# Scores, keys and queries of a fused attention kernel computed from 32-row strips in fp32, in groups

### What is the reference?

```python
def wmsa(x, wqkv, bqkv, wp, bp, n_heads, mask=None):      # twice, the second with shifted windows and a mask
    q, k, v = split(x @ wqkv + bqkv)
    attn = jnp.einsum('bwhnd,bwhmd->bwhnm', q, k) * scale
    if mask is not None:
        attn = attn + mask[None]
    attn = jax.nn.softmax(attn, axis=-1)
    return merge(jnp.einsum('bwhnm,bwhmd->bwhnd', attn, v)) @ wp + bp

# linear attention, on normalised tokens x
q = jax.nn.elu(x @ wq_w.T + wq_b) + 1.0                    # 32 channels -> 512 features
k = jax.nn.elu(x @ wk_w.T + wk_b) + 1.0
kv_cos = jnp.einsum('bshx,bshz->bhxz', k * cos, v)
kv_sin = jnp.einsum('bshx,bshz->bhxz', k * sin, v)
qkv = jnp.einsum('bshx,bhxz->bshz', q * cos, kv_cos) + jnp.einsum('bshx,bhxz->bshz', q * sin, kv_sin)
o = qkv / (q_cos . sum(k_cos) + q_sin . sum(k_sin) + 1e-05)
```

### What was edited?

The scores take only the 32 rows of their own quarter from a query operand that is kept once, and two units (neighbouring quarters, two banks) are issued together. The masks are added from the same strips. Keys and queries are one fp32 product of 32 rows each, issued in groups of up to three, each from another strip into another bank; the steps that use them come one group later. The linear bias is folded into the weights at setup through the last channel, which is set to one. The split into bf16 parts and its DMAs are gone. `AFTER` has new values for the shorter list of linear steps. `pr` has four slots instead of three and `kf` seven instead of four; ScalarE and VectorE walk the same groups in loops.

```diff
+KEY_BATCHES = [range(a, min(a + 3, KEYS)) for a in range(0, KEYS, 3)]
+QUERY_BATCHES = [range(a, min(a + 3, BLOCKS)) for a in range(0, BLOCKS, 3)]
+KF_SLOTS = 7
+
+
+def key_pairs(b):
+
+    done = (lambda n: min(3 * n, KEYS) // 2)
+    return range(done(b - 1), done(b)) if b > 0 else range(0)
+
+
+def query_chunks(b):
+
+    done = (lambda n: min(3 * n, BLOCKS) // GROUPS)
+    return range(done(b - 1), done(b)) if b > 0 else range(0)
...
-AFTER = (3, 1, 0, 1, 2, 1, 0, 1, 0, 3, 1, 0, 2, 2, 2, 2, 2, 0, 2, 4, 2, 1, 1, 2, 0, 3, 5, 1, 0, 1, 1, 3, 1, 0, 2, 2, 1,
...
+AFTER = (2, 0, 2, 2, 0, 1, 0, 1, 0, 1, 1, 0, 1, 0, 1, 0, 1, 0, 1, 0, 1, 0, 0, 1, 1, 2, 1, 0, 1, 0, 1, 1, 1, 0, 1, 0,
+         1, 1, 0, 1, 0, 0, 2, 2, 4, 4, 4, 0, 2, 0, 0, 1, 0, 1, 0, 0, 1, 0, 1, 1, 2, 2, 1, 4, 1, 1, 2, 1, 3, 2, 2, 2,
+         1, 3, 2, 1, 1, 0, 0, 2, 2, 0, 1, 4, 4, 6, 1, 2, 3, 3, 0, 0, 0)
...
-        qs = sb("qs", [128, 2, GROUPS, HALF])
+        qs = sb("qs", [128, 2, HALF])
...
-        hs = qs[:, 0, :, :]
+        hs = sb("hs", [128, GROUPS, HALF])
...
+        lxk = sb("lxk", [128, QTOK])
...
-            def place_split(n):
-
-                sp.wait_ge(split_ready, nth(n, 2, 1))
-                for g in range(GROUPS):
-                    for to, slot, part in SPLIT_SLOTS:
-                        dst = xsa if to == "a" else xsb
-                        sp.dma_start(dst[32 * slot:32 * slot + 32, g, :], lxparts[32 * g:32 * g + 32, part, :]).then_inc(split_placed[g], 16)
-
             def place_copies(n):
...
+            for k in range(2):
+                mm(wbank[k][:, :], fold_w[:, :], w_raw[:, k, :], stop=False)
+                last = mm(wbank[k][:, :], fold_b[:, :], bias_raw[:, k, :], start=False)
...
+            def scores_of_pair(n, t, j, u):
+
+                v, banks, last = u // GROUPS, [w_claim(pe, n, ("s", t, j, u + i)) for i in range(2)], [None, None]
+                for pp in range(2):
+                    todo = []
+                    for i in range(2):
+                        g = u % GROUPS + i
+                        rows = slice(32 * g, 32 * g + 32)
+                        for m in range(2):
+                            wc = 4 * v + 2 * pp + m
+                            dst = banks[i][64 * m:64 * m + WTOK, pp * HEADS * WTOK:(pp + 1) * HEADS * WTOK]
+                            low, right = g == GROUPS - 1 and j == 1, wc == WCOLS - 1
+                            cut = t == 1 and (low or right)
+                            last[i] = mm(dst, qs[rows, j, wc * WTOK:(wc + 1) * WTOK], kbd[rows, j, wc, :, :], stop=not cut)
+                            if cut:
+                                todo.append((i, dst, rows, {(True, False): 0, (False, True): 1, (True, True): 2}[(low, right)]))
+                    for i, dst, rows, kindno in todo:
+                        last[i] = mm(dst, C("maskq")[rows, kindno * WTOK:(kindno + 1) * WTOK],
+                                     C("maskk")[rows, kindno * HEADS * WTOK:(kindno + 1) * HEADS * WTOK], start=False)
+                for i in range(2):
+                    last[i].then_inc(w_fill(("s", t, j, u + i)), 1)
+
...
                 elif kind == "key":
-                    k = s[1]
-                    if k < KEYS:
-
-                        g, c = k // TILES, k % TILES
-                        bank = l_claim(pe, n, ("zk", k))
-                        if c == 0:
-                            pe.wait_ge(split_placed[g], 16 * len(SPLIT_SLOTS) * (n + 1))
-                        mm(bank[0:TILE, :], xsa[:, g, c * TILE:(c + 1) * TILE], wsa[:, 0, :], stop=False)
-                        mm(bank[0:TILE, :], xsb[:, g, c * TILE:(c + 1) * TILE], wsb[:, 0, :], start=False).then_inc(l_fill(("zk", k)), 1)
-                    if k >= 3 and k % 2 == 1:
-
-                        k -= 3
-                        bank = l_claim(pe, n, ("g",)) if k == 0 else lbank[lplace[("g",)][0]]
-                        if k == 0:
+                    if s[1] < len(KEY_BATCHES):
+
+                        for k in KEY_BATCHES[s[1]]:
+                            r, c = slice(32 * (k % GROUPS), 32 * (k % GROUPS) + 32), k // GROUPS
+                            bank = l_claim(pe, n, ("zk", k))
+                            mm(bank[0:TILE, :], lxk[r, c * TILE:(c + 1) * TILE], wkq[r, 0, :]).then_inc(l_fill(("zk", k)), 1)
+                    for p in key_pairs(s[1]):
+
+                        bank = l_claim(pe, n, ("g",)) if p == 0 else lbank[lplace[("g",)][0]]
+                        if p == 0:
                             pe.wait_ge(xs_ready, nth(n, 2, 1))
-                        pe.wait_ge(k_ready, nth(n, KEYS, k + 1))
+                        pe.wait_ge(k_ready, nth(n, KEYS, 2 * p + 1))
                         for odd in range(2):
-                            g, c = (k + odd) // TILES, (k + odd) % TILES
-                            last = mm(bank[64 * odd:64 * odd + 64, :], xs[:, c * GROUPS + g, :, :].rearrange("p i d -> p (i d)"), kf[:, (k + odd) % 4, :],
-                                      start=k == 0, stop=k == KEYS - 2)
-                        if k == KEYS - 2:
+                            k = 2 * p + odd
+                            last = mm(bank[64 * odd:64 * odd + 64, :], xs[:, k, :, :].rearrange("p i d -> p (i d)"), kf[:, k % KF_SLOTS, :],
+                                      start=p == 0, stop=p == KEYS // 2 - 1)
+                        if p == KEYS // 2 - 1:
                             last.then_inc(l_fill(("g",)), 1)
...
-                    _, j, u = s
-                    if u < BLOCKS:
-                        c, g = u // GROUPS, u % GROUPS
-                        tokens, features = slice(j * HALF, (j + 1) * HALF), slice(c * 128, (c + 1) * 128)
-                        bank = l_claim(pe, n, ("zq", j, u))
-                        mm(bank[:, 0:HALF], wsa[:, 1, features], xsa[:, g, tokens], stop=False)
-                        mm(bank[:, 0:HALF], wsb[:, 1, features], xsb[:, g, tokens], start=False).then_inc(l_fill(("zq", j, u)), 1)
-                    if u > GROUPS and u % GROUPS == 1:
-
-                        c = u // GROUPS - 1
+                    _, j, b = s
+                    if b < len(QUERY_BATCHES):
+                        for u in QUERY_BATCHES[b]:
+                            c, r = u // GROUPS, slice(32 * (u % GROUPS), 32 * (u % GROUPS) + 32)
+                            bank = l_claim(pe, n, ("zq", j, u))
+                            mm(bank[:, 0:HALF], wkq[r, 1, c * 128:(c + 1) * 128], lxk[r, j * HALF:(j + 1) * HALF])\
+                                .then_inc(l_fill(("zq", j, u)), 1)
+                    for c in query_chunks(b):
+
                         if c == 0:
                             pe.wait_ge(kb_ready, nth(n, 1, 0))
                         bank = l_claim(pe, n, ("d", j)) if c == 0 else lbank[lplace[("d", j)][0]]
-                        pe.wait_ge(q_ready, nth(n, 2 * BLOCKS, j * BLOCKS + u - 2))
+                        pe.wait_ge(q_ready, nth(n, 2 * BLOCKS, j * BLOCKS + c * GROUPS + GROUPS - 1))
...
-                    for g in range(GROUPS):
-                        last = nc.scalar.activation(qs[:, j, g, :], bank[:, 0:HALF], ACT.Identity, bias=qbias[:, t, g:g + 1],
-                                                    scale=C("qscale")[:, g:g + 1])
-                    last.then_inc(qs_ready, 1)
+                    nc.scalar.activation(qs[:, j, :], bank[:, 0:HALF], ACT.Identity, bias=qbias[:, t, 0:1], scale=DH ** -0.5).then_inc(qs_ready, 1)
...
-                    V.tensor_tensor(lxh[:, j * HALF:(j + 1) * HALF], bank[:, 0:HALF], lrs[:, j, :], ALU.mult).then_inc(lxh_ready, 1)
-                elif kind == "parts":
-
-                    j = s[1]
-                    tokens = slice(j * HALF, (j + 1) * HALF)
-                    high, middle, low = (lxparts[:, i, tokens] for i in range(PARTS))
-                    rest = lrs[:, j, :]
-                    dve.wait_ge(lxh_ready, nth(n, 4, j))
-                    V.tensor_copy(high, lxh[:, tokens]).then_inc(split_step, 1)
-                    dve.wait_ge(split_step, nth(n, 6, 3 * j))
-                    V.tensor_tensor(rest, lxh[:, tokens], high, ALU.subtract).then_inc(split_step, 1)
-                    dve.wait_ge(split_step, nth(n, 6, 3 * j + 1))
-                    V.tensor_copy(middle, rest).then_inc(split_step, 1)
-                    dve.wait_ge(split_step, nth(n, 6, 3 * j + 2))
-                    V.tensor_tensor(low, rest, middle, ALU.subtract).then_inc(split_ready, 1)
+                    if moe:
+                        V.tensor_tensor(lxh[:, j * HALF:(j + 1) * HALF], bank[:, 0:HALF], lrs[:, j, :], ALU.mult).then_inc(lxh_ready, 1)
+                    else:
+
+                        xk = lxk[:, j * HALF:(j + 1) * HALF]
+                        V.tensor_tensor(xk, bank[:, 0:HALF], lrs[:, j, :], ALU.mult).then_inc(scaled, 1)
+                        dve.wait_ge(scaled, nth(n, 2, j))
```

(141 more changed lines are left out.)

6 lines of the change are left out of this document (2 added, 4 removed).

### Where does the old version spend its time?

One profiled execution on the slowest core, in us unless ns is written; L12 is line 12 of the kernel. 1 busy time (PEld: TensorE's weight loads), 2 busy tenths in 40 slices (PEclk: granted clock), 3 DMA queues, 4 the chain that ended last, 5 costly groups with the idle time before them and its releaser, 6 DMA issues.

```text
span 7109.1 us, 137202 instructions
## 1 busy us (share of the span) xinstructions
PE 6392.3 (90%) x57524; PEld 3371.2 (47%) x57524; DVE 4673.5 (66%) x9656; ACT 3723.4 (52%) x7105; POOL 411.7 (6%) x164
## 2 busy tenths in 40 slices
PE   6989999999899999999988998999999989999896
PEld 4444444444444444444444444444444444444442
DVE  4666667666666666666666766666666667666665
ACT  3555555555555555455555555555555455555553
POOL 0000000000000000000000000000000000000000
PEclk9999999999999999999999999999999999999998
DMA  1000000000000000000000000000000000000000
GB/s 45 8 22 22 21 15 14 15 22 22 19 13 13 22 22 22 12 11 22 22 22 16 16 13 22 22 21 11 12 22 22 22 15 17 13 22 22 18 11 21
DMA packets 93089, 131.08 MB, mean 18 GB/s; under 512 B 22080, under 2 KB 75456, under 8 KB 91968
## 3 DMA queue, kind: packets, MB, share of 16 engines
q1 hardware_dynamic: 92480, 122.30, 6.8%
HBM read 19.45 MB, written 12.85 MB: 5 GB/s over the span
## 4 chain that ended last, share of the span: by engine, by line
PE 71%; DVE 18%; ACT 6%; issue 2%; SPq 1%; DMA 1%; DVEq 0%; ACTq 0%
PE lbank L586 35%; PE wbank L586 30%; PE wbank L696 6%; DVE vbd L1138 2%; SPq L553 1%; DVE qf L1230 1%; ACT pts L944 1%; DVE pr L1151 1%; DVE qf L1240 1%; ACT ex L981 1%; DVE mx L1149 1%; DMA xsb<-lxparts 1%; DVE qf L1266 1%; ACT xw L916 1%; DVE lxh L1173 1%
## 5 line engine op out<-in xcount | busy, mean ns | idle before, releaser
L944 ACT ACTIVATE pts<-wbank 98x392 f32<-98x392 f32 x1024 | 506.8, 495 | 791.8 <-PE wbank L696 782.4
L586 PE MATMUL wbank<-kbd,qs 128*49 128x196 f32 x8192 | 896.8, 343 | 17.0 <-DVE pr L1151 16.7
L941 ACT ACTIVATE pr<-pr 113x392 f32<-113x392 f32 x1024 | 539.6, 527 | 558.3 <-DVE pr L1151 555.0
L1240 DVE TENSOR_TENSOR qf<-qf,lbank 128x392 f32<-128x392 f32 x1024 | 535.0, 559 | 402.2 <-PE lbank L586 385.5
L1149 DVE TENSOR_REDUCE mx<-wbank 113x8 f32<-113x392 f32 x1024 | 574.9, 561 | 318.9 <-PE wbank L586 303.6
L1216 DVE SCALAR_TENSOR_TENSOR kf<-ex,lbank 112x512 f32<-112x512 f32 x896 | 578.3, 684 | 254.1 <-ACT ex L974 250.8
L1023 POOL TENSOR_TENSOR kbd<-ks,cst 128x1568 f32<-128x1568 f32 x128 | 359.0, 2826 | 6427.7 <-DVE ks L1130 6427.7
L586 PEld LDWEIGHTS wbank<-kbd,qs 128*49 128x49 f32 x8192 | 494.6, 126 | 457.8 <-issue 325.4
L981 ACT ACTIVATE ex<-lbank,cst 128x392 f32<-128x392 f32 x1024 | 560.5, 588 | 275.4 <-PE lbank L586 269.0
L974 ACT ACTIVATE ex<-lbank,cst 112x512 f32<-112x512 f32 x896 | 569.7, 683 | 206.2 <-PE lbank L586 206.0
L1230 DVE SCALAR_TENSOR_TENSOR qf<-ex,lbank 128x392 f32<-128x392 f32 x1024 | 540.7, 560 | 195.9 <-ACT ex L981 180.9
(11 more groups left out here) (160 smaller groups left out, 9259.1 us busy)
## 6 DMA issues: line engine op xcount, KB each, us to landing
qf<-lxh SPq DMA_DIRECT2D x512, 98.0 KB, 2.2
xsa<-lxparts SPq DMA_DIRECT2D x512, 49.0 KB, 1.9
xin<-x_dram SPq DMA_DIRECT2D x32, 392.0 KB, 4.6
xsb<-lxparts SPq DMA_DIRECT2D x256, 49.0 KB, 1.9
out_dram<-yo SPq DMA_DIRECT2D x32, 392.0 KB, 3.2
qf<-weights_dram SPq DMA_DIRECT2D x1, 1600.0 KB, 10.6
qf<-consts_dram SPq DMA_DIRECT2D x1, 1536.0 KB, 14.0
cst<-consts_dram SPq DMA_DIRECT2D x1, 1434.0 KB, 10.7
```

What stands on the lines that cost most here:

```text
L586: return nc.tensor.matmul(dst, lhsT, rhs, start=start, stop=stop)
L941: nc.scalar.activation(pr[:, (u - 1) % 3, :], pr[:, (u - 1) % 3, :], ACT.Exp).then_inc(p_ready, 1)
L944: nc.scalar.activation(pts[:, (u - 2) % PTS_SLOTS, :, :, :].rearrange("p a b (m q) -> p (a b) m q", m=2), bank[0:2 * WTOK, :].rearrange("p ...
L1240: V.tensor_tensor(qf[:, u, :], qf[:, u, :], bank[:, 0:HALF], ALU.mult).then_inc(qn_ready, 1)
```

### How fast was the old version?

| what | value |
|---|---|
| median of 3 runs | 7111.17 us (7107.66 to 7112.36) |
| the profiled execution | 7110.95 us, span 7109.1 us |
| mean granted TensorE clock | 0.978 of full |
| ScalarE (ACT) busy | 3723.4 us (52%) |
| GpSimd (POOL) busy | 411.7 us (6%) |
| chain that ended last | PE 71%, DVE 18%, ACT 6% |
| TensorE's wait for the placed parts (xsb from lxparts) | 37.4 us |

### What was predicted before the run?

TensorE was taken to bound the kernel, busy for 6392 of 7109 us. Scores, queries and keys would free 600 us at best; about three quarters, 460 us, were counted, giving 6650 us, range 6450 to 6880 us.

### What happened to the run time?

New time over old: 0.9754, so faster.

The changed kernel takes 6932.67 us (median of 4 runs, 6926.03 to 6946.02) against 7109.41 us before: a ratio of 0.9754, 95% interval 0.9737 to 0.9771. It is 177 us faster. The forecast was 6650 us with a range of 6450 to 6880 us, so the direction was right and the size was missed: less than half of the forecast gain came.

What follows compares the result with a forecast made beforehand.

Steps and rivals of the forecast that it cites:

- 600 at best: TensorE time the change could remove in all, from scores, queries and keys together: 600 us at best.
- Separate strips of rows run side by side: TensorE products on different 32-row strips overlap as column strips do; two score units take little more than one, 0.88 us.
- The forecast's rival: Row strips don't overlap: keys cost 380 us and queries 330 us more, scores win nothing; about 7750 us; slower given 0.07.
- Scores 400 us, queries 90, keys 113 at best: TensorE savings: paired scores at best 400 us of 897, grouped queries 90 us of 338, grouped keys 113 us of 385.
- Three quarters of it reach the end: Of the 600 us of TensorE work removed, about three quarters, 460 us, come off the kernel's time.
- The quarter that the forecast held back: Part of the 600 us not counted as gain: groups claiming three banks, more VectorE waits, perhaps weight loads of short products.

### Why was the prediction right about the sign and wrong about the size?

**The main cause of the measured time.** The change takes TensorE's work away, but TensorE's clock falls: the mean granted clock goes from 0.978 to 0.918, the time at half clock (1.2 GHz) from about 313 to 1139 us. That takes back 350 to 385 us of TensorE time, an estimate worked out below. When fp32 products that no result needs, on all 128 rows, were added to the changed kernel, two in a wait for VectorE and one ahead of each group of queries, the clock rose to 0.961 and the kernel took 6793.1 instead of 6932.7 us. So a large part of the missing gain is the clock's.

**How much.** Added up over the two profiled traces, TensorE is busy at half clock for 281 us before and for 1051 us after, 770 us more. From its start to the start of the next work, a pair of score units takes 0.81 us at full and 1.49 us at half clock. So of each busy microsecond at half clock 0.46 are lost, and 0.5 at most: 350 to 385 us in all. TensorE's busy time nevertheless fell by 84 us, so its work, counted at full clock, fell by about 435 to 470 us, where the forecast had 600 at best. Its idle time fell too, from 7109 - 6392 = 717 to 6944 - 6308 = 636 us. Less work and 81 us less idle time, minus what the clock took back, are the 165 us between the two traces. How much faster the kernel would be at the clock of before isn't shown, as other waits could grow then.

**What made the clock fall.** With the scores back on 128 rows, one unit at a time, and everything else as changed, new table included, the clock was 0.968 and the time 6964.9 us. The same 28 extra products per image gave 6982.3 us at clock 0.950 on 128 rows and 7349.5 us at 0.887 on the 32 rows of one strip. So the new order of the steps doesn't make the fall by itself. Idle time doesn't account for the difference either, 585 us with the extra products on 128 rows and 573 us on 32, and in one stretch of 13 us of the changed kernel TensorE was busy for all 13.00 us at clock 0.50, while with the scores put back on 128 rows it was busy for 12.90 us of the same 13 us, in much the same steps, at clock 1.00. What the runs show is that products on few rows let the clock fall and products on all rows hold it. Idle time may still have a part in when a fall begins: in the 7 us ahead of that stretch TensorE was busy for 5.37 us. The kernel before, though, was busy for only 5.80 of 8 us from 3032 us on and kept its full clock in these and the next 8 us:

```profile
3032.00:3040.00 8.00, 5.80 (x33) 4.01 (x31) 7.76 (x17) 5.35 (x10) 2.25 (x1) 1.00 0.11 27
3040.00:3048.00 8.00, 6.84 (x50) 4.44 (x48) 7.56 (x23) 3.41 (x6) 3.36 (x2) 1.00 0.32 80
```

The Trainium skill, "TensorE: Matmul & The Clock Gate", Part 1, has the gate follow how busy the engine has been. By that rule a busier TensorE keeps its full clock; the stretch at 13.00 of 13.00 us and half clock doesn't fit if busy means the profile's busy time, and there the measurement decides.

**"Separate strips of rows run side by side": right, but not for all groups.** At full clock a pair of score units, 16 records, takes 0.88 us, where one unit took 0.87 us before. Three keys, 6 records, take 1.12 us in most groups. Of the 167 groups of three queries that lie wholly at full clock, 70 take 0.93 to 0.95 us, 31 take 1.41 and 63 take 1.88 us: there two products, or all three, start one after the other. What keeps them apart isn't shown. The Trainium skill, "TensorEngine Tiling (Array Packing)", Key Properties, says that different tiles run weight loads and matmuls in parallel; the pairs of scores and the short groups agree with it. The forecast's rival, about 7750 us with no overlap, didn't come. (Its own terms, 380 and 330 us on top of 7109, give 7820 us.)

**"Scores 400 us, queries 90, keys 113 at best": about right for the scores, wrong for the queries.** The following are TensorE's times from each record's start to the next one's, without idle time, added up over the traces. The scores fell from 792 to 454 us even with their share of low clock, 338 us of the 400. The masks, which the forecast left out, fell from 169 to 94 us. The keys fell from 439 to 372 us, 68 us of the 113. The queries rose from 424 to 503 us; with the scores put back on 128 rows, at a mean clock of 0.968, they took 424 us, so they saved nothing. The forecast priced a query at 0.33 us, which the trace before has at 0.41 us, and a group of three at 0.65 us, which takes 0.86 us from its start to the next work at best and, as just said, often far more. A group with a single query takes 0.85 us as well. With the linear part alone changed the kernel was 145 us faster, but TensorE was then busy for 6444 us against 6392 before: that gain came from less idle time, 523 instead of 717 us.

**"Three quarters of it reach the end": the step that failed.** The forecast priced every product at the full clock that the trace of before showed in nearly all its stretches, and had no term for a clock that depends on the products themselves. That term is 350 to 385 us. The 600 us of work were also about 130 to 165 us too many, above all for the queries and the keys. The quarter that the forecast held back, 140 us, was meant for waits. Some of them did grow: TensorE's wait for ScalarE's copies of the transposed probabilities rose from 34 to 125 us and that for VectorE's subtraction from 17 to 56 us. Others went, such as the 37 us for the placed parts, and in all TensorE waits less than before.

**The range.** 6450 to 6880 us missed 6933 us by 53 us, since a falling clock was in neither its upper end nor in the rival named.

### What carries over to other kernels?

When products with a short contraction are moved from the whole array to strips of rows, count the gain twice: once by the columns at full clock, and once with the granted clock of the stretch after. Count the groups that really run side by side, too: their durations in the timeline show it, not the number of strips. If the clock falls, look at which stretches it falls in, and try a few unneeded products on all 128 rows where TensorE waits or ahead of the thinnest groups; here two in a wait and twelve ahead of the queries of each image were worth 140 us. When units are issued in pairs or triples, look at the order of the other engines again, since one late bank then stops the whole group.

### What did the runs show of the hardware that was not expected?

- TensorE, busy for 13.00 of 13.00 us by the profile, stayed at clock 0.50 (1.2 GHz) while its products were strips of 32 rows, transposes and 32-column products; near 3028 us it rose again. With the scores put back on 128 rows it was busy for 12.90 of the same 13 us at clock 1.00.
- The same extra instruction holds the clock or lowers it depending on its rows: 0.950 with 128, 0.887 with 32, against 0.918 without it. Only these two were compared; what lies between is open, and so is whether the columns of the weights matter in the same way.
- More work on the engine with the most busy time made the kernel faster: 6793.1 against 6932.7 us, with products of 237 us busy time that no result needs.
- Three products on three strips of rows into three banks take 0.93 us when they start together and 1.88 us when each starts 0.48 us after the one before; both happen at full clock, and TensorE counts as busy in between.
- Pairs of score units under the old table of steps made the kernel slower than it was, 7629.2 against 7109.7 us: 596 us of waits for VectorE's subtraction, up to 9.9 us at once, at a mean clock of 0.899.
